# Routing of a mixture of experts moved between the score tiles of the first attention batch

## The edit

The attention of batch 0 starts right behind the logits. The first queries and keys are projected inside the logits loop; its input comes from the transposed tokens of batch 0 already at hand. The splits of the weights into a high and a low part run inside that loop as well, ScalarE normalises the odd batches, small weights are loaded by ScalarE's queue, and position strips are waited for by pair of heads. The routing is cut into pieces (`route`), each placed behind a score tile of batch 0 on VectorE. The running sum over tiles on VectorE (L661 to L671) is replaced by matmuls: counts by tile, totals, and the product of the tile counts with a triangle. Dense gates are made by multiplying the exponentials with the 0/1 sheet of choices on VectorE instead of on GpSimd, and are transposed one batch at a time, at eight places of batches 0 and 1. The dispatch has two token buffers and one semaphore for each batch, and reads the slots in place. Sheets are moved to other buffers, and the sheets of choices are bf16.

```diff
@@ buffers
-        x_all = sheets_high[:, 0:2, :, :].rearrange("p a b (t d) -> p (a b t) d", d=D)
+        x_all = part_of_arena(16, B).rearrange("p (t d) -> p t d", d=D)
-        shared_pro = [xr[:, :, :].rearrange("p t d -> p (t d)"), rest[:, :, :].rearrange("p t d -> p (t d)")]
+        shared_pro = [part_of_arena(16 + c, 1) for c in range(B)]
+        is_choice = [by_expert(arena[:, 5 * S + k * half_sheet:5 * S + (k + 1) * half_sheet].bitcast(BF16)) for k in range(TOP)]
+        place, work = (by_expert(arena[:, 12 * S + k * NT * E:12 * S + (k + 1) * NT * E]) for k in range(2))
+        GATES_AT = [(0, 5), (0, 6)] + [(1, hp) for hp in range(1, 7)]
@@ sync
+            load_strips(0, 4)
+            sp.wait_ge(even_ready, B // 2)
+            sp.wait_ge(odd_ready, B // 2)
             for a in range(2):
                 sp.dma_start(xn_dram[...], xn_half[a]).then_inc(xn_stored, 16)
+            load_strips(4, 8)
             for c in range(B):
                 sp.wait_ge(shared_done, c + 1)
-                sp.dma_start(shared_dram[c], shared_pro[c % 2]).then_inc(shared_stored[c % 2], 16)
-                load_strips(c, c + 1)
+                sp.dma_start(shared_dram[c], shared_pro[c]).then_inc(shared_stored, 16)
+                load_strips(B + c, B + c + 1)
...
+            load_tokens(1)
             sp.wait_ge(zeros_ready, 1)
             for a in range(ZERO_DMAS):
                 sp.dma_start(blank[a], zeros[:, 0:ZERO_ROWS * D]).then_inc(slots_zeroed, 16)
+            sp.wait_ge(shared_stored, 16 * B)
+            store_gates(0, 2)
+            load_sums(0)
+            load_tokens(2)
+            store_gates(2, B)
+            load_sums(1)
@@ gpsimd
-            with pool.Fori(0, B) as i:
-                pool.dma_start(xr[:, :, :], xn_dram[...]).then_inc(dispatch_loaded, 16)
...
-                pool.wait_ge(dispatched, 16 * QT * TOP * (i + 1))
+            for i in range(B):
+                pool.wait_ge(dispatch_loaded[i % 2], 16 * (i // 2 + 1))
+                cleared()
+                for t in range(QT):
+                    for k in range(TOP):
+                        g.indirect_dma_start(out=slots_dram[:, :], out_offset=bass.IndirectOffsetOnAxis(ap=slot_of[:, i * QT + t, k:k + 1], axis=0),
+                                             in_=tokens[i % 2][:, t, :], in_offset=None).then_inc(dispatched[i], 16)
+                    if t == 0 and 1 <= i < B - 1:
+                        pool.wait_ge(dispatched[i - 1], 16 * QT * TOP)
+                        fetch(i + 1)
@@ vector
+            def tally_tiles():
+                dve.wait_ge(counted, 1)
+                settle(w.tensor_copy(tile_counts, ctx_bank[0:NT, 0:E]))
+                w.tensor_tensor(prior, earlier[0:NT, 0:NT].unsqueeze(2).broadcast_to([NT, NT, E]),
+                                tile_counts.unsqueeze(1).broadcast_to([NT, NT, E]), ALU.mult).then_inc(prior_ready, 1)
...
+            def route(hp, k):
+                if (hp, k) == (0, 1):
+                    tally_tiles()
+                if (hp, k) == (0, 3):
+                    tiles_per_expert()
+                if (hp, k) == (0, 6):
+                    first_tiles()
+                if (hp, k) == (0, 7):
+                    read_ranks()
+                if (hp, k) in ((1, 4), (2, 0), (2, 6)):
+                    pick_places(((1, 4), (2, 0), (2, 6)).index((hp, k)))
+                if (hp, k) in ((1, 6), (2, 4), (3, 0)):
+                    sum_places(((1, 6), (2, 4), (3, 0)).index((hp, k)))
+                if (hp, k) == (3, 4):
+                    shift_logits()
+                if (hp, k) == (3, 6):
+                    map_tiles()
+                if (hp, k) == (4, 4):
+                    sum_exps()
+                if (hp, k) == (4, 6):
+                    keep_chosen()
+                if (hp, k) == (5, 0):
+                    read_map()
+                if (hp, k) == (5, 4):
+                    divide_gates()
@@ vector, attend
+                    if begins and k == 0:
+                        dve.wait_ge(strips_loaded[hp], 32)
...
+                    if begins and m == 0:
+                        low_queries(1, 1)
+                    if begins and m in (2, 3):
+                        copy_values(0, m - 2)
+                    if begins and m in (4, 5):
+                        double_queries(1, 1, m - 4)
+                    if begins:
+                        route(hp, k)
@@ vector, prologue
-            dve.wait_ge(bias_stored, 16)
             for c in range(B):
...
+                if 3 <= c < 6:
+                    k, wx = c - 3, (wq, wk, wv)[c - 3]
+                    dve.wait_ge(split_high, k + 1)
+                    w.tensor_tensor(wx[:, LOW, :], raw[k], wx[:, HIGH, :].bitcast(F32), ALU.subtract).then_inc(split_low, 1)
+            low_queries(0, 0)
             for a in range(2):
+                double_queries(0, 0, a)
+                low_keys(0, 0, a)
             dve.wait_ge(xn_stored, 32)
+            dve.wait_ge(bias_stored, 16)
@@ scalar
+            act.wait_ge(shared_stored, 16 * B)
@@ tensor
+            def count_tiles():
+                pe.wait_ge(chosen_ready, B)
+                for e in range(E):
+                    last = T.matmul(ctx_bank[0:NT, e:e + 1], chosen[:, :, e], ones[:, 0:1], start=True, stop=True)
+                last.then_inc(counted, 1)
+            def count_all():
+                pe.wait_ge(prior_ready, 1)
+                T.matmul(att_bank[:, 0:E], ones[0:NT, :], tile_counts, start=True, stop=True).then_inc(totalled, 1)
+            def rank_tokens():
+                pe.wait_ge(totals_read, 1)
+                half = NT // 2
+                for a, rank in enumerate((att_bank, ctx_bank)):
+                    T.matmul(rank[:, 0:half * E], earlier[:, :], chosen[...], start=True, stop=False)
+                    last = T.matmul(rank[:, 0:half * E], ones[0:NT, :], prior[...], start=False, stop=True)
+                last.then_inc(ranked, 1)
...
+                    if begins and m == 0:
+                        project_queries(1, 1)
+                        count_tiles()
+                    if begins and m in (1, 2):
+                        pe.wait_ge(split_low, 3)
+                        project_values(0, m - 1, 2, 0, 1)
+                    if begins and m == 2:
+                        count_all()
+                    if begins and m == 4:
+                        rank_tokens()
...
+                    if begins and (hp, k) == (4, 7):
+                        turn_map(p)
+                    if early and k == 7 and (i, hp) in GATES_AT:
+                        turn_gates(i, hp, p)
```

More of the change, by code:

```diff
@@ L150, in attention_moe @@
[L150 to L156, removed]
@@ new lines, in attention_moe @@
+        half_sheet = NT * E // 2
+        logits = by_expert(xin_rest[:, :, :].rearrange("p t d -> p (t d)")[:, 0:NT * E])
+        chosen = by_expert(picked_words[:, 2 * S:2 * S + half_sheet].bitcast(BF16))
+        is_choice = [by_expert(arena[:, 5 * S + k * half_sheet:5 * S + (k + 1) * half_sheet].bitcast(BF16)) for k in range(TOP)]
+        place, work = (by_expert(arena[:, 12 * S + k * NT * E:12 * S + (k + 1) * NT * E]) for k in range(2))
+        assert 5 * S + TOP * half_sheet <= 8 * S and 2 * NT * E <= 4 * S and half_sheet <= S
@@ L162, in attention_moe @@
+        prior = by_expert(arena[0:NT, 12 * S + NT * E:12 * S + NT * E + half_sheet].bitcast(BF16))
+        slot_f = attT[:, 0:NT * TOP].rearrange("p (t k) -> p t k", k=TOP)
+        tile_id, expert_f, past = (attT[:, a:b] for a, b in ((96, 97), (97, 98), (98, 98 + E)))
+        tile_counts = attT[0:NT, 130:146].bitcast(BF16)[:, 0:E]
+        assert NT * TOP <= 96 and 98 + E <= 130
         experts = arena[:, 0:E * WCOLS].rearrange("p (e w) -> p e w", w=WCOLS)
@@ L238, in attention_moe, with gates_sent @@
         TOKENS_AT = 6 * PAIR + 4
+        GATES_AT = [(0, 5), (0, 6)] + [(1, hp) for hp in range(1, 7)]
+        assert len(GATES_AT) == B
+        def gates_sent(i, hp):
+            return sum(at <= (i, hp) for at in GATES_AT)
         def half_of(a):
@@ L309, in load_tokens, with load_sums, store_gates @@
                 sp.dma_start(xs[:, :, :], xn_dram[bass.ds(i * QT, QT)].rearrange("t p d -> p t d")).then_inc(xs_loaded, 16)
-            sp.wait_ge(xn_stored, 32)
[L312 to L316, removed]
+            def load_sums(i):
+                sp.wait_ge(att_ready, cnt(i))
+                sp.dma_start(shared[:, :], shared_dram[bass.ds(i, 1)].rearrange("a d s -> d (a s)")).then_inc(shared_loaded, 16)
+                sp.dma_start(gatesT[:, :], gates_dram[bass.ds(i, 1)].rearrange("a e s -> e (a s)")).then_inc(gates_loaded, 16)
+            def store_gates(first, end):
+                for c in range(first, end):
+                    sp.wait_ge(gates_copied, c + 1)
+                    sp.dma_start(gates_dram[c], gates_pro[c % 2]).then_inc(gates_stored[c % 2], 16)
+                for c in range(2):
+                    sp.wait_ge(gates_stored[c], 16 * end // 2)
```

(82 more changed lines are left out.)

352 lines of the change are left out of this document (147 added, 205 removed).

## What the kernel has to compute

```python
xn = _layernorm(x)
# attention
q, k, v = ((xn @ W).reshape(B, S, 16, 64) for W in (Wq, Wk, Wv))
scores = einsum('bqhd,bkhd->bhqk', q, k) / 8 + position_bias      # bias by bucket of k - q
ctx = einsum('bhqk,bkhd->bqhd', softmax(scores), v).reshape(B, S, 1024)
attn = ctx @ Wo
# experts
shared = gelu(xn @ ws1 + bs1) @ ws2 + bs2
vals, idx = top_k(softmax(xn @ Wr + br), 3)
routed = sum over e of gate_e * (gelu(xn @ We1[e] + Be1[e]) @ We2[e] + Be2[e])
out = x + attn + shared + routed + xn
```

## Baseline

| | |
|---|---|
| median of 3 runs | 1198.55 us (1198.24 to 1198.72) |
| the profiled execution | 1199.29 us |
| its span | 1197.8 us |
| mean granted TensorE clock | 0.974 |
| busy TensorE, VectorE, ScalarE, GpSimd | 92%, 74%, 72%, 26% |

### Its profile

One profiled execution on the slowest core, in us unless ns is written; L12 is line 12 of the kernel. 1 busy time (PEld: TensorE's weight loads), 2 busy tenths in 40 slices (PEclk: granted clock), 3 DMA queues, 4 the chain that ended last, 5 costly groups with the idle time before them and its releaser, 6 DMA issues.

```text
span 1197.8 us, 24243 instructions
## 1 busy us (share of the span) xinstructions
PE 1104.5 (92%) x6969; PEld 788.5 (66%) x6969; DVE 892.2 (74%) x2751; ACT 866.6 (72%) x2003; POOL 316.9 (26%) x356
## 2 busy tenths in 40 slices
PE   4728999999979989999999999999999999999997
PEld 2415676767658975666776666766676667767764
DVE  7897777877755558887877777777777787777773
ACT  2525788778856657777878767886788778887885
POOL 1330654654001137772240006000600051002000
PEclk9868999999999989999999999999999999999999
DMA  5937111112047741110010002000200020000000
GB/s 163 323 120 269 50 49 45 62 57 63 1 177 210 212 126 49 48 49 19 21 53 2 2 22 54 2 1 3 67 8 1 4 58 17 2 1 21 2 1 10
DMA packets 68100, 73.15 MB, mean 61 GB/s; under 512 B 6465, under 2 KB 55904, under 8 KB 67712
## 3 DMA queue, kind: packets, MB, share of 16 engines
q1 hardware_dynamic: 39392, 38.10, 10.0%
q0 software_dynamic: 8224, 19.41, 5.6%
q10 hardware_dynamic: 20352, 14.04, 3.6%
HBM read 41.60 MB, written 29.93 MB: 60 GB/s over the span
## 4 chain that ended last, share of the span: by engine, by line
PE 77%; DVE 9%; issue 5%; ACT 3%; DVEq 3%; DMA 2%; SPq 1%; ACTq 0%
PE bank L997 20%; PE bank L977 18%; PE bank L1033 9%; PE bank L1034 9%; PE bank L1007 5%; PE bank L941 4%; PE bank L943 3%; PE bank L942 3%; PE bank L984 2%; DVEq L723 2%; DVE ctxT L518 2%; DVE arena L731 1%; DVE q_high L498 1%; ACT arena L793 1%; ACT arena L769 1%
## 5 line engine op out<-in xcount | busy, mean ns | idle before, releaser
L793 ACT ACTIVATE arena<-arena,zmin 128x512 f32<-128x512 f32 x512 | 371.4, 725 | 154.6 <-DVE zmin L560 150.6
L560 DVE CUSTOM_DVE_ANT_0 arena<-bank,strip 128x512 f32<-128x512 f32 x512 | 350.5, 688 | 110.8 <-issue 101.0
L769 ACT COPY arena<-bank 128x512 f32<-128x512 f32 x512 | 294.5, 576 | 62.5 <-PE bank L977 59.3
L977 PE MATMUL bank<-mirror,arena 128*128 128x128 f32 x2048 | 314.9, 277 | 10.9 <-ACT arena L769 10.9
L977 PEld LDWEIGHTS bank<-mirror,arena 128*128 128x128 f32 x2048 | 240.8, 141 | 120.3 <-ACT arena L793 39.8
L1033 PE MATMUL bank<-keys,q_high 128*128 128x512 f32 x512 | 251.1, 490 | 12.8 <-DVE zmin L560 6.6
L997 PE MATMUL bank<-arena 128*64 128x256 f32 x2048 | 251.7, 389 | 0.2 <-DVE arena L540 0.2
L997 PEld LDWEIGHTS bank<-arena 128*64 128x64 f32 x2048 | 137.3, 138 | 104.3 <-issue 40.7
L1034 PE MATMUL bank<-keys,q_low 128*128 128x512 f32 x512 | 204.5, 399 | 0.0
L446 POOL TENSOR_TENSOR rest<-xr,xin 128x512 f32<-128x512 f32 x8 | 10.2, 1277 | 436.6 <-DVE o L534 436.5
L1033 PEld LDWEIGHTS bank<-keys,q_high 128*128 128x128 f32 x512 | 98.1, 192 | 40.9 <-issue 25.1
(11 more groups left out here) (179 smaller groups left out, 1308.6 us busy)
## 6 DMA issues: line engine op xcount, KB each, us to landing
expert_slots<-picked SPq DMA_DIRECT2D x16, 512.0 KB, 5.1
picked<-expert_slots SPq DMA_DIRECT2D x32, 256.0 KB, 3.0
expert_outputs<-arena ACTq DMA_DIRECT2D x32, 256.0 KB, 3.2
strip<-bias_by_position SPq DMA_DIRECT2D x16, 448.0 KB, 5.9
xr<-normalised POOLq DMA_DIRECT2D x16, 256.0 KB, 3.3
arena<-in_expert_rows_dram ACTq DMA_DIRECT2D x1, 2698.5 KB, 8.7
arena<-_attn_hidden_states_dram SPq DMA_DIRECT2D x8, 256.0 KB, 4.5
normalised<-arena SPq DMA_DIRECT2D x2, 1024.0 KB, 5.8
```

The lines of the kernel that those rows point to most:

```text
L560: w.tensor_tensor_reduce(out=probs[:, m % RING, :], in0=score_bank[m % 2][:, :], in1=strip[:, u, (QT - 1 - qt) * P:(QT - 1 - qt) * P + S], ...
L769: a_.copy(pT[:, half % 2, a, :, m % 2 * P:(m % 2 + 1) * P], turn_bank[m % 2][:, :].rearrange("p (k q) -> p k q", k=QT)).then_inc(pT_ready, 1)
L793: a_.activation(tile, tile, ACT.Exp, bias=zmin[:, k:k + 1], scale=-1.0, accum_out=psums[:, parity, qt, a:a + 1]).then_inc(exped, 1)
L977: last = T.transpose(turn_bank[m % 2][:, kt * P:(kt + 1) * P], probs[:, m % RING, kt * P:(kt + 1) * P], mirror[:, :])
```

## A guess before measuring

TensorE paces the steady loop; before it, a chain on VectorE and of gate transposes does. 47 us saved, less 13 us (first pair), 6 us (middle pairs) and 4 us (gate transposes), net about 24 us: 1174 us, between 1162 and 1186.

## On the chip

The kernel now needs 1.2% less time.

| | before | after |
|---|---|---|
| median | 1198.39 us (1197.97 to 1198.72, 4 runs) | 1183.31 us (1181.33 to 1187.0, 4 runs) |
| ratio | 1 | 0.9878, 95% interval 0.9853 to 0.9902 |
| the profiled execution and its span | 1199.29 us, 1197.8 us | 1181.33 us, 1179.9 us |
| first score tile on VectorE (start) | 99.58 us | 61.33 us |
| first tile of batch 1's last head pair | 322.73 us | 306.38 us |

The kernel is 15.1 us faster by the medians, 1.2%. The first score tile starts 38.3 us earlier; by the end of the two early batches 16.3 us of that are left. (The profiled execution is the fastest of its four; the 17.9 us between the two spans are a little more than the medians differ.)

The account below looks back on a forecast made before the run.

Parts of the forecast that it names:

- 47 us saved ahead of the first score tile: Before the attention: taking the chain of splits, scans, slot sheets and gate transposes out of the way saves 47 us.
- 23 us given back behind it: Behind the first score tile: 13 us in the first pair, 6 us in the middle pairs, 4 us for gate transposes.
- The start: Ahead of the first tile: logits loop, first queries and keys, and stores remain; first exponential at 52 us.
- The three weight splits: In the logits loop: VectorE now also has three weight splits in it, some 4 us.
- the last store: Ahead of the first exponential: strips stand in the same queue before this store, whose buffers the probabilities reuse; exponential at 52 us.
- The first pair: First head pair: 31 tiny count matmuls, rank matmuls and engine round trips let it grow from 12 to 25 us, 13 us.
- first-query work: VectorE, first six head pairs: 4.6 us, part of 25 to 27 us added where some 19 to 20 are free.
- The middle pairs: Middle pairs of the first six: charged 6 us for VectorE work exceeding its free time.
- The gate transposes: Between score tiles: gate transposes and copies, eight times four on a full TensorE, cost 4 us.
- The dispatch: On GpSimd: takes 148.6 us, starts near 107, ends well ahead of the second early attention's end near 317, costs nothing.
- The way to the other side: First 64 score tiles: broken double buffering adds 0.8 us each, 51 us against 47 saved, ending at 1203 us; slower 0.04.

## Afterwards

### Why the prediction was nearly right in sum, with a step that failed

The kernel takes 1183.3 us in place of 1198.4, 15.1 us less. The forecast was 1174 us, within 1162 to 1186: 47 us saved ahead of the first score tile, 23 us given back behind it. Measured were 38.3 and, up to the last head pair of the two early batches, 21.9 us. The time lies 2.7 us inside the upper end of the range. That the second sum came so near is in part luck: its terms were off in both directions, as told below. (A head pair, or pair, is eight score tiles; pairs 0 to 15 are those of batches 0 and 1.)

**The main cause of the measured time.** The chain of routing work that ran before the attention is gone from there: the first score tile is reduced at 61.33 us instead of 99.58 us, 38.3 us earlier. In the two early batches 21.9 us of this are given back, 16.0 of them in the first pair, so that pair 15 (the last of batch 1) starts 16.3 us earlier, and the load of the expert weights, at 324.53 instead of 340.87 us, as well. That is the gain.

**The start: the step that failed.** The forecast took 52 us for the first exponential and counted 47 us saved. It was 63.73 us for the exponential and 61.33 us for the tile ahead of it, 9 us less saved than counted. Two delays were left out of the sum. First, TensorE starts its logits loop at 24.43 us instead of 19.55 us, 4.9 us later, since the tokens come in late: the weights are now on a second DMA queue and are loaded beside them, a token load takes 8.5 us to land where it took 4.5 us, and the statistics end at 21.0 us instead of 14.7 us. With the large weights loaded behind the tokens the statistics ended 3.0 us earlier and the first tile came at 58.2 us, so these weights are about half of the delay; the other half is the second token load, which VectorE could start on only at 9.74 us in that run, against 6.38 us before. The Trainium skill, DMA: Bandwidth & Descriptors, section Queues, rings and completion order, says that each DMA engine takes turns between the queues that have work for it; the landing times agree, but for the second token load they do not show it as the cause, as the DMA engines of that run were busy only 0.61 from 6 to 8 us. Second, the logits loop takes TensorE 32.4 us (24.43 to 56.80) where it took 28.1 us before (19.55 to 47.63), 4.3 us longer: its first matmuls run slow until 36 us (a group of two takes 2.05 us where it takes 1.10 us later), before only until 26 us, which is 2.9 us, and it now holds two projections of 1.1 us each; together these more than make up the 4.3 us. The three weight splits, 3.5 us of VectorE, did not change TensorE's pace of 3.05 us a batch. The 4.9 and 4.3 us are the 9 us. Why the first matmuls are slow for longer is not shown; the granted clock reads 1.00 there. Behind the loop stands VectorE's work on the first queries and keys, 4.7 us (56.56 to 61.3), which the forecast named; the last store, which it also named, landed at 62.4 us and holds up the first exponential, not the first tile.

**The first pair: 13 us forecast, 16.0 us measured.** The forecast let it grow from 12 to 25 us; it was 10.4 us and is 26.4 us. The forecast gave as the cause the counts, the ranks and the round trips between the engines, and here its mechanism was wrong though its number is near. With all routing pieces of this pair left out it still took 21.6 us; so they are 4.8 us of it, and another 2.6 us in the second pair, whose start they leave at half clock. With the two value products left out too, and the second pair's queries copied earlier on ScalarE, it took 13.1 us. So the larger part is work that stood ahead of the first tile before and was only moved behind it, with the waits and the half clock that go with it: about 8 of the 38.3 us were never saved. The forecast had counted it only as 4.6 us of first-query work in VectorE's sum over six pairs, without the waits of TensorE. How much of the 8 is the work and how much the clock stays open. Copying the queries earlier, alone, brought 1.2 us in a single execution, and four filler matmuls ahead of the first tile brought nothing (median 1183.55 us): the clock fell to 0.50 all the same when TensorE waited inside the pair. The Trainium skill, TensorE: Matmul & The Clock Gate, Part 1: The HAM clock gate, has it that "the default state is throttled, and activity releases the throttle"; this trace agrees with the first half, with a clock that falls to 0.50 behind a wait of 3.1 us at 59.9 us, and shows that busy time alone does not decide the second: from 60 to 64 us TensorE was busy 4.00 of 4 us and stayed at 0.50 until some 74 us, and 3.50 of 4 us in the run with 13.1 us, where 1.00 came back by 64 us.

**The middle pairs: 6 us forecast, 5.2 us measured** (pairs 1 to 5). The reckoning was that 25 to 27 us of VectorE work meet some 19 to 20 us of free time. Without the pieces of these pairs, 3.2 us went; another 2.6 us are the half clock at the start of pair 1 and go with the first pair's pieces, as said above. Without either these pairs are 0.8 us shorter than before. Ten passes of 1.2 us, 12 us of VectorE with their small steps aside, so cost about a quarter of their length between the score tiles of these pairs.

**The gate transposes: 4 us forecast, no more than 0.7 us measured** (pairs 6 to 14, with all else that changed there). The forecast charged them at full length because TensorE was busy 19.90 of 20 us in the steady loop. A group of four takes 0.36 us of TensorE's time (166.75 to 167.11 us), 2.9 us for all eight. Inside the kernel after, pairs 9 to 14, which have a group each, take 0.00 to 0.12 us more than the same pairs of batch 3, which have none. So a busy share of 99% did not mean that there was no room; where they found it was not tried.

**The dispatch: no cost, as forecast.** It starts at 125.1 us, since the slots come late, and issues its last indirect DMA at 254.0 us, long before the early attention ends. The forecast had it start "near 107, as before"; in the trace of before it starts at 119.6 us, a misreading that cost nothing.

**The way to the other side** (each of the first 64 tiles 0.8 us longer) did not come: the first pair lost 2.0 us for each tile, the second 0.4 us, the others less, and the first 64 tiles together 0.33 us each.

**What stays open.** From the first tile of batch 2 on the attention's code on TensorE differs only in where one small matmul stands, yet this part takes 754.8 us after, 758.5 us before, 765.8 us without the first pair's routing, 763.0 us without any, and 765.4 us in the run with 13.1 us. The other three edited kernels, which keep all pieces, take 755.4 to 756.4 us. So leaving pieces out of batch 0 came with 7 to 11 us in a part whose text none of them touches (the slots, the expert map or the gates that it reads do differ), most of it at the edges of the loop over batches (see below), and the medians of those three kernels hide that much of what the pieces cost. The 4.8, 7.3 and 3.2 us are therefore read from tile starts of single profiled executions, and the medians alone (1181.6 us without the first pair's pieces, with an interval that overlaps that of the kernel after) would not show them.

### What to carry to other kernels

When work is moved from ahead of a loop into it, count three sums and not two: what leaves the path, what must still run ahead of the first iteration, and what was only moved behind it and lands in iterations that have no slack yet. The first iterations were the worst host here: VectorE waited 3.0 us for a copy on ScalarE that was queued behind the wait for a store, TensorE 1.9 us for VectorE behind it, and TensorE, with such waits between its products, ran at half clock here for some 14 us. Put extra pieces where the loop is in its steady state (here the VectorE pieces of pairs 1 to 5, ten passes of 1.2 us among them, cost 3.2 us, against 7.3 us for the four pieces of pair 0, two long passes among them, with their matmuls).

### What the runs showed of the hardware

**Half clock lasted some 14 us in the ramp, and filling one gap only moved it.** In the kernel after, TensorE stands at 0.50 from 64 to 72 us with 2.1 and 2.6 of 4 us busy; a product of three matmuls takes about 1.6 us (66.70 to 68.3) where it takes 1.0 us at full clock (77.87 to 78.8). Closing one 3 us gap with fillers moved the fall by about 4 us, counted from the first tile, and saved nothing. With the two value products gone 1.00 was back some 10 us earlier; which property of the work brings it back is not shown.

**The edge of the loop over batches cost several us, and not the same from kernel to kernel.** The edge is where the loop jumps back to its start for the next batch. The matmul of the next score tile behind pair 7 of batch 3, on TensorE's timeline, of the kernel before, after, and without the first pair's routing:

```profile
690.40 0.49 PE L1033 MATMUL bank<-keys,q_high 128*128 128x512 f32 x1 [2.27 <-issue]
```

```profile
673.85 0.49 PE L1143 MATMUL bank<-keys,q_high 128*128 128x512 f32 x1 [1.79 <-issue]
```

```profile
668.36 0.79 PE L1138 MATMUL bank<-keys,q_high 128*128 128x512 f32 x1 [3.44 <-issue]
```

No semaphore that the profile shows ends these waits. Pair 7 takes 15.9 us where the next batch follows in straight code (batches 6 to 7), and 18.6, 18.1 and 21.8 us at this edge. With three such edges, two kernels differ by up to 9 us in a run. From 664 to 669 us of the last of these kernels the DMA engines moved nothing but five packets of the instruction queues; that the wait is one for instructions is a guess that no run tests.

**Two queues were no faster than one.** In the first 20 us the DMA engines moved 4.51 MB on the one queue before and 4.58 MB on two queues after, and were busy until about 18.5 us in both. What changed is the order in which the pieces landed: the tokens, with which the chain begins, were on their way until 18.55 us.
